# Opening, mask products and last rows of a two-layer gated cross-attention kernel

### Which function is being tuned?

```python
x = x + jnp.tanh(g_xattn[0]) * _L0_xattn_ref(_layernorm(x, axis=-1), ctx_1024, ...)
x = x + jnp.tanh(g_ffn[0]) * _L0_ffn_ref(_layernorm(x, axis=-1), ...)
x = x + jnp.tanh(g_xattn[1]) * _L1_xattn_ref(ctx_1024, _layernorm(x, axis=-1), mask_BxSxS2_ik0, ...)
x = x + jnp.tanh(g_ffn[1]) * _L1_ffn_ref(_layernorm(x, axis=-1), ...)

# _L1_xattn_ref(kv, q, mask, ...)
query = _layernorm(q @ Wq + bq, qn_scale, qn_bias)
key = _layernorm(kv @ Wk + bk, kn_scale, kn_bias)
value = _layernorm(kv @ Wv + bv, vn_scale, vn_bias)
...
scores = jnp.einsum('bhqd,bhkd->bhqk', query, key) / jnp.sqrt(jnp.asarray(D_K, query.dtype))
scores = jnp.where(m == 0, NEG_INF, scores)
probs = jax.nn.softmax(scores, axis=-1)
out = jnp.einsum('bhqk,bhkd->bhqd', probs, value)
...
return out @ Wo + bo
```

### Which lines change?

- Opening of the masked layer: chunk 0's x is transposed around the first keys' product on TensorE, and its split stands ahead of the keys' evictions and of the split of the values' weights on VectorE and ScalarE.
- The second batch's values are normalised, and the output weights' low half is taken, behind the second chunk's maxima; the tail of these values is placed in the second chunk.
- Masks of the transposed scores: the sixteen 32 x 32 diagonal tiles of the array take the place of four full products; they are issued behind the score products, and the mask comes in five pieces for each chunk.
- The normalised queries are kept whole (four tiles, where the low half will stand) instead of in a ring of two.
- In the last chunk of each layer the rows are finished one by one; in the second layer ScalarE does the rounding there, and each row has a store of its own.

```diff
@@ -227,7 +227,9 @@
                                  for i, x in enumerate(("hi", "lo"))]
         if norm:
             qn = at("qn", EARLY, [P, QT, D])
-            q_full = at("q_full", EARLY + 4 * T2, [P, 2, CHUNK])
+            mask_main = at("mask_main", EARLY + 4 * T2, [P, QT, CHUNK], BF16)
+            mask_tail = at("mask_tail", MIDDLE + 4 * T2, [P, CHUNK], BF16)
+            q_raw = at("q_raw", MIDDLE + 5 * T2 + T8, [P, KT, CHUNK])
...
@@ -363,10 +367,15 @@
             def load_masks(it):
                 if it:
                     sp.wait_ge(mask_done, it)
-                    sp.wait_ge(maskT_done, it)
                 sp.dma_start(mask_in[:, :, :], w["mask"][it].rearrange("q p k -> p q k"))\
                     .then_inc(mask_loaded, 16)
-                sp.dma_start(maskT_in[:, :, :], w["maskT"][it]).then_inc(mask_loaded, 16)
+
+            def load_maskT(it, i):
+                if it < NCH:
+                    g = PIECES * it + i
+                    if g >= 2:
...
@@ -647,13 +675,11 @@
             def q_front_norm(it, ts):
                 for t in ts:
                     act.wait_ge(qT_ps, KT * it + t + 1)
-                    if KT * it + t >= 2:
-                        act.wait_ge(q_lo, KT * it + t - 1)
-                    nc.scalar.activation(q_full[:, t % 2, :], bank[t % 2][:, :], ACT.Identity,
+                    nc.scalar.activation(q_raw[:, t, :], bank[t % 2][:, :], ACT.Identity,
                                          scale=q_col[:, 0, t:t + 1], bias=q_col[:, 1, t:t + 1])\
                         .then_inc(q_filled, 1)
                     act.wait_ge(q_filled, KT * it + t + 1)
-                    nc.scalar.activation(qT1[0][:, t, :], q_full[:, t % 2, :], ACT.Copy)\
+                    nc.scalar.activation(qT1[0][:, t, :], q_raw[:, t, :], ACT.Copy)\
                         .then_inc(q_hi, 1)
...
@@ -740,9 +766,12 @@
                 nc.scalar.activation(h[0][u % HB][:, :], at_grid[u % AB][:, :], ACT.Identity,
                                      bias=grid_bias[:, 4:5]).then_inc(h_hi, 1)
 
+            if given:
+                xT_front(0, range(KT))
             for name in (("wv",) if given else ("ctx0", "wk", "ctx1", "wv", "wq")):
                 front.round_hi(act, name)
-            xT_front(0, range(KT))
+            if not given:
+                xT_front(0, range(KT))
             pick_front()
...
@@ -767,8 +796,8 @@
                 neg_front(it)
                 xT_front(it + 1, (2, 3))
                 exps_tail(it)
-                if it == 0:
-                    v_tail_of(0)
+                if it < B:
+                    v_tail_of(it)
                 if not norm:
                     if more:
...
@@ -796,8 +825,6 @@
                 c_evict(it, 2)
                 if it:
                     cT_back(it - 1, (2, 3))
-                else:
-                    v_tail_of(1)
                 c_evict(it, 3)
                 if more and norm:
...
@@ -847,6 +874,13 @@
                             ahead.round_hi(act, name)
             if norm:
                 rounded_hi(MT * NCH - 1)
+                for q in range(QT):
+                    act.wait_ge(y_bias, QT * last + q + 1)
+                    nc.scalar.activation(y_at[:, q, :], y_at[:, q, :], ACT.Identity,
+                                         bias=grid_bias[:, 3:4]).then_inc(y_up, 1)
+                    act.wait_ge(y_up, q + 1)
+                    nc.scalar.activation(y_at[:, q, :], y_at[:, q, :], ACT.Identity,
+                                         bias=grid_bias[:, 4:5]).then_inc(y_round, 1)
 
         @block.vector
         def _(dve):
@@ -868,17 +902,20 @@
                         .then_inc(x_norm, 1)
 
             def mask_front(it):
-                dve.wait_ge(mask_loaded, 32 * it + 32)
+                dve.wait_ge(mask_loaded, 16 * it + 16)
                 if it:
                     dve.wait_ge(max_ps, NM * it)
                 nc.vector.tensor_scalar(mask_add[:, :, :], mask_in[:, :, :], 0, -BIG,
                                         ALU.is_equal, ALU.mult).then_inc(mask_done, 1)
 
-            def maskT_front(it):
+            def maskT_front(it, i):
+                g = PIECES * it + i
+                dve.wait_ge(maskT_in_sem[g % 2], 16 * (g // 2) + 16)
                 if it:
-                    dve.wait_ge(score_ps, NS * it)
-                nc.vector.tensor_scalar(maskT_add[:, :, :], maskT_in[:, :, :], 0, -BIG,
-                                        ALU.is_equal, ALU.mult).then_inc(maskT_done, 1)
+                    dve.wait_ge(score_ps, NS * it if i else NS * (it - 1) + KT)
+                nc.vector.tensor_scalar(mask_main[:, i - 1, :] if i else mask_tail[:, :],
+                                        maskT_in[:, g % 2, :], 0, -BIG, ALU.is_equal,
+                                        ALU.mult).then_inc(maskT_done, 1)
 
...
@@ -1016,8 +1053,11 @@
 
             def y_plain(f):
                 dve.wait_ge(xg_done, NCH + f + 1)
-                dve.wait_ge(h_used, MT * f + MT)
+                if f < last:
+                    dve.wait_ge(h_used, MT * f + MT)
                 for q in range(QT):
+                    if f == last:
+                        dve.wait_ge(h_row, q + 1)
                     nc.vector.scalar_tensor_tensor(xg[:, q, :], score[:, q, :], gate_f, xg[:, q, :],
                                                    ALU.mult, ALU.add).then_inc(yf_done, 1)
...
@@ -1081,6 +1121,7 @@
                                         keys.hi[:, b, :, :].bitcast(F32), ALU.subtract).then_inc(k_lo, 1)
 
             if given:
+                xT_front(0)
                 kv_evict(0)
...
@@ -1097,20 +1138,23 @@
                 kv_evict(2)
                 front.take_lo(dve, "wq")
                 kv_evict(3)
-            xT_front(0)
+                xT_front(0)
             dve.wait_ge(consts_in, n_consts)
             if norm:
                 for u in range(4):
                     k_normalise(u)
                 mask_front(0)
-                maskT_front(0)
+                maskT_front(0, 0)
+                maskT_front(0, 1)
                 q_rows_front(0, (0, 1))
                 norm_stats(1)
                 q_rows_front(0, (2, 3))
                 q_norm_stats(0)
                 norm_apply(1)
                 q_norm_apply(0)
+                maskT_front(0, 2)
                 kv_evict(4)
+                maskT_front(0, 3)
                 kv_evict(5)
...
@@ -1152,31 +1198,32 @@
                     q_norm_stats(it + 1)
                     norm_stats(it + 2)
                     q_norm_apply(it + 1)
-                    mask_front(it + 1)
                 else:
                     norm_apply(it + 2)
                 if it:
                     c_back(it - 1, (0, 1))
-                elif norm:
-                    v_normalise(2)
-                    v_normalise(3)
                 if norm:
+                    mask_front(it + 1)
+                    maskT_front(it + 1, 0)
                     norm_apply(it + 2)
                     qT_front(it + 1, (0, 1))
                 if it:
                     c_back(it - 1, (2, 3))
-                else:
-                    front.take_lo(dve, "wd")
                 for m in range(NM):
                     max_of(it + 1, m)
-                    if m == 1 and norm:
-                        qT_front(it + 1, (2, 3))
-                    if m == 3 and norm:
-                        maskT_front(it + 1)
+                    if m in (2, 3) and norm:
+                        qT_front(it + 1, (m,))
+                    if m in (4, 6, 10, 13) and norm:
+                        maskT_front(it + 1, {4: 1, 6: 2, 10: 3, 13: 4}[m])
                     if it and m in (7, 11, 14):
                         y_back(it - 1, (m - 6) // 4)
                 if it:
                     y_back(it - 1, 3)
+                else:
+                    if norm:
+                        v_normalise(2)
+                        v_normalise(3)
+                    front.take_lo(dve, "wd")
             xT_front(NCH)
             recip_of(last - 1)
...
@@ -1246,12 +1293,21 @@
                     for name in {8: ("wq",), 11: ("wk",), 15: ("ctx0", "ctx1")}[m]:
                         ahead.take_lo(dve, name)
             if norm:
+                dve.wait_ge(xg_loaded, 16 * (NCH + last))
+                gelu_parts(MT * NCH - 1)
                 rounded_lo(MT * NCH - 2)
-                gelu(MT * NCH - 1)
+                gelu_sum(MT * NCH - 1)
                 rounded_lo(MT * NCH - 1)
-                y_add_bias(last)
-                for q in range(QT):
-                    y_rounded(last, q)
+                for q in range(QT + 1):
+                    if q < QT:
+                        dve.wait_ge(h_row, q + 1)
+                        nc.vector.tensor_tensor(y_at[:, q, :], score[:, q, :], out_bias[:, :], ALU.add)\
+                            .then_inc(y_bias, 1)
+                    if q:
+                        dve.wait_ge(y_round, QT * last + q)
```

(99 more changed lines are left out.)

### Where does the old version spend its time?

One profiled execution on the slowest core, in us unless ns is written; L12 is line 12 of the kernel. 1 busy time (PEld: TensorE's weight loads), 2 busy tenths in 40 slices (PEclk: granted clock), 3 DMA queues, 4 the chain that ended last, 5 costly groups with the idle time before them and its releaser, 6 DMA issues.

```text
span 2512.4 us, 32079 instructions
## 1 busy us (share of the span) xinstructions
PE 2432.6 (97%) x12840; PEld 1837.3 (73%) x12864; DVE 1435.9 (57%) x2382; ACT 1081.7 (43%) x1754; POOL 246.4 (10%) x223
## 2 busy tenths in 40 slices
PE   7999999999999999999789999999999999999997
PEld 5666677688888888888555666665878888888885
DVE  5555665542222221223666555554888888888986
ACT  4443434442222222222333333334666666666664
POOL 1021112210000000000301111112000000000000
PEclk9999999999999999999899999999999999999998
DMA  3111112411100110110211111121501101000000
GB/s 124 61 58 51 51 51 87 160 61 51 51 17 34 51 35 16 51 68 34 99 54 55 55 61 64 64 81 52 187 18 34 51 17 51 34 34 34 34 34 17
DMA packets 87940, 140.91 MB, mean 56 GB/s; under 512 B 4848, under 2 KB 27760, under 8 KB 87792
## 3 DMA queue, kind: packets, MB, share of 16 engines
q1 hardware_dynamic: 87792, 138.87, 16.2%
HBM read 105.30 MB, written 33.55 MB: 55 GB/s over the span
## 4 chain that ended last, share of the span: by engine, by line
PE 40%; DVE 8%; ACT 2%; issue 1%; DMA 0%; SPq 0%; POOL 0%; DVEq 0%; ACTq 0%
PE l_lay_bank L69 18%; PE l_lay_score L69 11%; PE l_lay_values L1431 1%; PE l_lay_score L1360 1%; PE l_lay_score L1414 1%; PE l_lay_score L1408 1%; PE l_lay_score L1362 1%; PE l_lay_values L1435 1%; PE l_lay_sums L1443 1%; DVE l_at_at_next L999 1%; DVE l_at_h_lo L1013 1%; DVE l_at_at_next L992 1%; DVE l_at_full L988 1%; DVE l_at_full L981 1%; DVE l_at_maxes L934 1%
## 5 line engine op out<-in xcount | busy, mean ns | idle before, releaser
L69 PE MATMUL l_lay_score<-l_at_tw_hi,l_at_h_hi 128*128 128x512 f32 x1024 | 402.0, 393 | 6.5 <-DVE l_at_h_lo L1013 6.1
L69 PE MATMUL l_lay_bank<-l_at_xTf_hi,l_at_tw_hi 128*128 128x512 f32 x1024 | 400.1, 391 | 0.0
L69 PE MATMUL l_lay_score<-l_at_tw_hi,l_at_h_lo 128*128 128x512 f32 x1024 | 399.3, 390 | 0.0
L69 PE MATMUL l_lay_score<-l_at_tw_lo,l_at_h_hi 128*128 128x512 f32 x1024 | 399.3, 390 | 0.0
L69 PE MATMUL l_lay_bank<-l_at_xTf_hi,l_at_tw_lo 128*128 128x512 f32 x1024 | 398.4, 389 | 0.0
L69 PE MATMUL l_lay_bank<-l_at_xTf_lo,l_at_tw_hi 128*128 128x512 f32 x1024 | 398.4, 389 | 0.0
L973 DVE TENSOR_TENSOR l_at_h_lo<-l_at_full,l_at_h_hi 128x512 fp32r<-128x512 f32 x128 | 99.2, 775 | 465.9 <-ACT l_at_h_hi L714 465.9
L709 ACT ACTIVATE l_at_full<-l_lay_bank,l_at_lay_b 128x512 f32<-128x512 f32 x128 | 88.4, 690 | 457.7 <-PE l_lay_bank L69 457.7
L69 PEld LDWEIGHTS l_lay_score<-l_at_tw_hi,l_at_h_hi 128*128 128x128 f32 x1024 | 192.6, 188 | 50.7 <-DVE l_at_h_lo L1013 11.6
L69 PEld LDWEIGHTS l_lay_score<-l_at_tw_hi,l_at_h_lo 128*128 128x128 f32 x1024 | 192.6, 188 | 40.5
L69 PEld LDWEIGHTS l_lay_bank<-l_at_xTf_hi,l_at_tw_lo 128*128 128x128 f32 x1024 | 192.2, 188 | 40.2
(11 more groups left out here) (219 smaller groups left out, 4100.6 us busy)
## 6 DMA issues: line engine op xcount, KB each, us to landing
both_x_in<-stream SPq DMA_DIRECT2D x25, 1024.0 KB, 5.6
l_at_xg<-stream SPq DMA_DIRECT2D x23, 1024.0 KB, 5.5
stream<-l_at_xg SPq DMA_DIRECT2D x22, 1024.0 KB, 4.3
l_at_tw_raw<-in_l_w SPq DMA_DIRECT2D x64, 256.0 KB, 5.5
both_x_in<-in_x SPq DMA_DIRECT2D x9, 1024.0 KB, 7.6
out<-l_at_xg SPq DMA_DIRECT2D x8, 1024.0 KB, 4.3
l_at_xg<-in_x SPq DMA_DIRECT2D x7, 1024.0 KB, 5.4
l_at_maskT_in<-in_maskT SPq DMA_DIRECT2D x8, 512.0 KB, 4.6
```

What stands on the lines that cost most here:

```text
L69: done = nc.tensor.matmul(out, lhs[a], rhs[b], start=first and n == 0, stop=last and n == len(passes) - 1)
```

### How fast was the old version?

| | before |
|---|---|
| time, median of 3 | 2514.96 us (2514.63 to 2515.41) |
| time of the profiled execution | 2514.2 us |
| its span | 2512.4 us |
| TensorE (PE) busy | 2432.6 us, 97% |
| VectorE (DVE) busy | 1435.9 us, 57% |
| ScalarE (ACT) busy | 1081.7 us, 43% |
| GpSimd (POOL) busy | 246.4 us, 10% |
| mean granted TensorE clock | 0.991 of full speed |

### Faster or slower?

The edit saved 1.6% of the run time.

| | before | after |
|---|---|---|
| time, median | 2514.8 us (2513.13 to 2515.41, 4 runs) | 2475.0 us (2473.75 to 2476.99, 4 runs) |
| span of the profiled execution | 2512.4 us | 2475.2 us |
| TensorE busy | 2432.6 us | 2414.1 us |
| TensorE's waits for the maxima, 1186 to 1860 us | 15.7 us, 16 times | 6.5 us, 12 times |

The ratio is 0.9844, with a 95% interval of 0.9826 to 0.9861: about 39 us less. The span lost 37.2 us. TensorE's busy time fell by only 18.5 us, so the other half of the gain is time in which TensorE had stood idle.

A forecast was written before the change was run, and what follows sets the result against it. The prediction took TensorE to set the pace, so time is won where it waits, runs at the low clock or does less. Terms 7 + 2 + 3 + 13 + 4.5 = 29.5 us, kept as 28: 2487 us, range 2474 to 2501.

The forecast's parts named there:

- The step that failed: Second chunk's maxima, masked layer: taking VectorE work out from in front of them shortens TensorE's waits, worth 3 us.
- The masks: Masks of the transposed scores: sixteen small tiles cut a head group from about 1.0 to 0.65 us, 13 us in all.
- The opening: Masked layer's start: x ahead of the keys hides TensorE's 3.67 and 1.50 us waits; with the clock, 7 us.
- the layer change: End of the first layer: finishing per row shortens the 2.73 us of VectorE work before the masked layer, worth 2 us.
- The last rows: Kernel's end: VectorE's chain per row ends about 3 us behind the last product, last store slightly sooner; 4.5 us.
- The prediction's way to end slower: Mask tiles issue-bound or serial: 1.6 us a group, adding 25 us, ending about 2525 us; chance of slower 0.03.

### Why the time fell by 39 us, and what the prediction had of it

The prediction was 2487 us, 28 us less than before, with a range that reached down to 2474. It had the direction and four of the parts, and was 12 us short, because it left out the largest. That 2475.0 us still lies inside the range, by 1 us, is due to the range's width: no sum in the prediction comes to it.

**The main cause is four parts of about 10 us each**, measured by undoing them one at a time in the changed kernel (2475.0 us):

| put back as before | time, us | cost, us | in its own stretches of the traces, us | forecast, us |
|---|---|---|---|---|
| splits of query tiles 2 and 3 behind maximum 1 | 2486.3 | 11.3 | 10.0 | not in the sum |
| masks by full 128x128 products | 2486.1 | 11.1 | 12.1 | 13 |
| x of chunk 0 behind the keys | 2484.4 | 9.4 | 9.8 | 7 |
| last chunk of both layers | 2483.3 | 8.3 | 7.3 | 2 + 4.5 |
| values and output weights' split ahead of the maxima | 2474.4 | -0.6 | -1.7 | 3 |

The costs add to 39.5 us beside the 39.8 us between the medians. Each is uncertain by about 5 us, and the times come from more than one chip (by the ratios to the kernel before on the same chip they are 11.8, 11.1, 10.1, 9.3 and 0.3 us), so this sum alone does not show that the parts are independent. For two of them the traces do: a steady chunk (the five from chunk 2 on) lost 3.17 us, and the splits (1.35 us) and the masks (1.78 us), each put back alone, make 3.13 us of it.

**The step that failed: what happens inside the maxima.** The prediction gave 3 us to the move of the second batch's values and of the output weights' split, because the longest of TensorE's waits for VectorE, 2.8 us, lies in the second chunk's maxima. That wait has another cause. The scores are first computed for their maxima, which VectorE reduces in sixteen steps (0 to 15); between them it splits the queries, that is, it makes their low halves by a subtraction. On VectorE, both late splits of the queries (tiles 2 and 3) stood behind maximum 1. They need ScalarE's rounding, which was not there yet; VectorE idled 1.28 and 0.64 us in a steady chunk while a maximum lay ready, and TensorE, which needs the bank of that maximum, waited 1.23 us. This happens in all seven chunks that have a next one; a steady chunk is 1.35 us longer by it, and once the wait is 2.8 us. With only the two splits moved behind maxima 2 and 3, the kernel before fell from 2513.9 to 2504.5 us, and its waits for the maxima from 15.7 to 6.5 us. With only the splits moved back, the changed kernel rose to 2486.3 us and its waits to 14.7 us. The edit is two lines of the diff, and the prediction passed it by: it read the wait's total and its longest, and did not follow one of them back through VectorE's list. The missed part, 9 to 11 us, is most of the 12 us by which the forecast was short. The errors of the other parts nearly cancel: the values and the masks gave 5.5 us less than forecast, the opening and the ends 4.2 us more.

**The values and the weights.** Moving them was worth nothing: with them back ahead of the maxima the kernel took 2474.4 us. The second chunk's maxima do not get shorter (58.20 against 58.22 us for the stretch, TensorE's waits for them 2.7 against 2.6 us): there the VectorE work is hidden either way; but behind the maxima it delays the next x's low half, and TensorE waits 1.6 us there.

**The masks.** The prediction took 0.65 us for a group of sixteen tiles with its changes of shape, against 1.0 us for four full products. The trace has 0.36 us for the tiles and 0.33 us saved for a head group (the scores of four heads), as forecast (2.11 us from the group's start to the next work before, 1.69 after, and 0.09 more ahead of it). This size is right partly by luck: the 0.41 us that the prediction took for four row tiles is the modelled length of their row, while from start to start they hold the engine for 0.23 us. The sixteen tiles do overlap: one by one at a product's 0.23 us they would take 3.7 us, an estimate, as no run has such tiles one by one. The Trainium skill, TensorE: Matmul & The Clock Gate, section Part 3: Packing small matmuls — row/col tiling, states a speed-up of 10.6 for sixteen 32x32 tiles. The trace agrees roughly: the estimated 3.7 over 0.36 is 10. In a steady chunk the tiles are worth 1.78 us. In chunk 0 of the changed kernel's trace they seem worth nothing (58.22 us against 58.23 with full masks), because the granted clock of one 15 us stretch was 0.89 instead of 1.00. In two other kernels with the same tiles that stretch had 1.00 and chunk 0 took 56.5 us, so they are worth 1.7 us there too; what sets off the dip is open.

**The opening.** Mechanism right, a little more than the 7 us forecast: 7.6 us between the traces, 9.4 us when put back. The two waits for x's low half (3.67 and 1.50 us) are gone, and with them most of the slow stretch behind them: 6.6 us at a granted clock of 0.50 became 2.9 us at 0.51. From the layer's first TensorE work to the queries' transposes the mean rose from 0.88 to 0.95. Put back alone, x behind the keys costs 2.3 us more in the trace than between the two kernels: the first wait is 5.45 us, and the clock is back at its full level later (0.88 from 1221.0 to 1241.5 us, against 1.00 from 1222 us in the kernel before).

**The ends.** 2 us for the layer change were right (5.19 to 3.21 us). The last rows were put at 4.5 us and measured 6.8 between the two traces, of which 5.3 us are the change's: with the last chunk put back alone the stretch to the end is 5.3 us longer. The prediction had VectorE's chain end about 3 us behind the last product; it ends 5.6 us behind its start, instead of 7.5, and so gave 1.8 us and not some 4. Behind it 2.0 us were won, where the last store is 256 KB (2.0 us from issue to landing, median of the four) instead of 1024 KB (4.3 us); the prediction had "a little" for it. And 1.4 us lie ahead of the last product, which it did not have: the order of the last GELU's parts cut the last wait from 1.90 to 0.55 us. The remaining 1.6 us are the last twelve products, at a granted clock of 0.60 in the trace of the kernel before. Two other kernels with the old ending and the same wait (1.93 and 1.91 us) ran them at 1.00, so nothing ties this part to the change. That the 5.3 us came near the 4.5 us forecast is luck: its terms were mis-sized both ways.

**The prediction's way to end slower** (small tiles bound by issue, 0.1 us each) did not happen; 0.36 us for sixteen is 0.023 us each.

### What carries over to other kernels?

When an engine waits for another's result, follow one such wait back through that engine's own list: what stood in front of the needed instruction, and was that itself idle? Here an instruction that had to wait for a third engine sat in front of work that was ready, and moving it one or two maxima down was worth as much as replacing all mask products (11.3 and 11.1 us). Work moved out of a busy loop was worth nothing here, since the loop hid it, and it delayed what came right behind the loop by 1.6 us. Sixteen 32x32 tiles with blocks of the identity are a cheap way to add a mask, if the changes of tile shape (about 0.1 us each) are few. A difference between two traces that comes with another granted clock is not yet the change's: look whether other kernels with the same code in that stretch have it too.

### What did the runs show of the hardware?

Sixteen 32x32 bf16 tiles with 512 columns hold TensorE for 0.36 us, loads of weights included; four 128x128 products take 0.97 us. The tiles alone were cheaper than the forecast implied (about 0.4 us), and the changes of shape, about 0.1 us each, took up the difference. The granted clock dipped in single stretches of one execution and not of another with the same instructions there: over 15 us of chunk 0 it was 0.89 in the changed kernel and 1.00 in two others with the same tiles, which is 58.2 against 56.5 us for the chunk; over the last twelve products it was 0.60 in the kernel before and 1.00 in two others with the same ending, which is 1.6 us. What sets this off was not found.
